# Reordering the set-up loads, the first projections and the start of loop 1 in a hybrid attention kernel

**Profiler page.** One profiled execution on the slowest core, in us unless ns is written; L12 is line 12 of the kernel. 1 busy time (PEld: TensorE's weight loads), 2 busy tenths in 40 slices (PEclk: granted clock), 3 DMA queues, 4 the chain that ended last, 5 costly groups with the idle time before them and its releaser, 6 DMA issues.

```text
span 2698.1 us, 45282 instructions; the slowest of 8 cores (2690.6 to 2698.1 us)
## 1 busy us (share of the span) xinstructions
PE 2272.1 (84%) x14541; PEld 1080.0 (40%) x14541; DVE 1508.2 (56%) x3259; ACT 1760.0 (65%) x2012; POOL 212.6 (8%) x263
## 2 busy tenths in 40 slices
PE   1789999999999999999989657888887778878883
PEld 1442222233233333333323135666565665555551
DVE  3435768566666746666653345555555115656666
ACT  2659788888788888888878556666665114444442
POOL 1240000000000000000000011111111001011010
PEclk9889999999999999999999878989898868888886
DMA  8319000000000020000020433333332703434432
GB/s 190 122 34 141 1 1 1 1 1 1 1 1 1 24 41 8 26 13 20 1 63 3 113 90 93 96 95 95 94 95 64 216 21 87 118 98 114 118 96 77
DMA packets 53835, 166.68 MB, mean 62 GB/s; under 512 B 5223, under 2 KB 5224, under 8 KB 53608
## 3 DMA queue, kind: packets, MB, share of 16 engines
q0 software_dynamic: 24560, 68.60, 14.3%
q1 hardware_dynamic: 29048, 95.18, 10.0%
HBM read 144.28 MB, written 44.04 MB: 70 GB/s over the span
## 4 chain that ended last, share of the span: by engine, by line
PE 59%; DVE 19%; issue 12%; ACT 6%; DMA 2%; DVEq 1%; POOL 0%; ACTq 0%; POOLq 0%; SPq 0%
PE psA L734 10%; PE psB L712 9%; PE psB L745 7%; PE psB L746 7%; PE psB L694 5%; PE psB L1473 4%; DVE BIG L1403 3%; PE psA L426 3%; PE psA L1781 3%; DVE SCR L1236 2%; PE psB L1756 2%; DVE SCR L1407 2%; DMA BIG<-ind 2%; DVE WA L1382 1%; PE psA L1108 1%
## 5 line engine op out<-in xcount | busy, mean ns | idle before, releaser
L778 ACT ACTIVATE BIG<-psA,negC 128x1024 bf16<-128x1024 f32 x1024 | 1124.5, 1118 | 205.1 <-PE psA L734 203.3
L745 PE MATMUL psB<-BIG,WA 128*128 128x512 bf16 x1024 | 392.9, 384 | 24.2 <-DVE SCR L815 23.7
L734 PE MATMUL psA<-BIG,WA 64*128 64x512 bf16 x2048 | 402.1, 389 | 9.1 <-ACT BIG L778 3.4
L746 PE MATMUL psB<-BIG,WA 128*128 128x512 bf16 x1024 | 391.4, 382 | 0.0
L734 PEld LDWEIGHTS psA<-BIG,WA 64*128 64x128 bf16 x2048 | 100.6, 93 | 451.3 <-issue 451.3
L823 DVE RECIPROCAL SCR<-SCR 64x128 f32<-64x128 f32 x256 | 231.9, 929 | 5.3
L1145 ACT ACTIVATE SCB<-SCR 128x1024 bf16<-128x1024 f32 x96 | 101.2, 1054 | 148.0 <-DVE SCR L1236 101.2
L1764 ACT ACTIVATE WA<-psB,isig 128x512 bf16<-128x512 f32 x64 | 43.7, 682 | 233.0 <-PE psB L1756 233.0
L842 DVE CAST BIG<-psB 128x512 bf16<-128x512 f32 x66 | 45.6, 692 | 213.1 <-PE psB L694 213.1
L745 PEld LDWEIGHTS psB<-BIG,WA 128*128 128x128 bf16 x1024 | 100.4, 98 | 160.7 <-issue 71.8
L1473 PE MATMUL psB<-BIG 128*128 128x256 bf16 x1024 | 152.0, 313 | 14.5 <-ACT BIG L1539 14.5
(11 more groups left out here) (264 smaller groups left out, 3116.8 us busy)
## 6 DMA issues: line engine op xcount, KB each, us to landing
SCR<-bet POOLq DMA_DIRECT2D x64, 512.0 KB, 6.7
SCR<-x SPq DMA_DIRECT2D x56, 512.0 KB, 4.2
xres<-SCR SPq DMA_DIRECT2D x32, 512.0 KB, 2.6
SCR<-xres SPq DMA_DIRECT2D x32, 512.0 KB, 4.0
xout<-SCR SPq DMA_DIRECT2D x32, 512.0 KB, 2.8
m_d<-BIG SPq DMA_DIRECT2D x3, 2048.0 KB, 7.7
BIG<-m_d POOLq DMA_DIRECT2D x3, 2048.0 KB, 11.7
BIG<-wq POOLq DMA_DIRECT2D x4, 1024.0 KB, 34.0
```

The lines of the kernel that those rows point to most:

```text
L734: ins = t.matmul(psA[:, (n % 2) * 1024 + a * 512:(n % 2) * 1024 + (a + 1) * 512], latT[a * 64:(a + 1) * 64, kt * 128:(kt + 1) * 128], qTp[ ...
L745: t.matmul(psB[:, 0:512], LAv[:, kt, 64:192], p[:, 0:512], start=(kt == 0), stop=(kt == NKT - 1))
L746: t.matmul(psB[:, 512:1024], LAv[:, kt, 0:128], p[:, 512:1024], start=(kt == 0), stop=(kt == NKT - 1)).then_inc(S["at_pv"], 1)
L778: s.activation(PT[:, (n % 4) * 1024:(n % 4 + 1) * 1024], psA[:, (n % 2) * 1024:(n % 2 + 1) * 1024], AF.Exp, bias=negC[:, n // NKT:n // NKT ...
```

**Old kernel.**

| what | value |
|---|---|
| time, median of 3 (lowest to highest) | 2699.72 us (2698.22 to 2812.96) |
| profiled execution: time, span of the slowest core | 2699.66 us, 2698.1 us |
| spans of the 8 cores | 2690.6 to 2698.1 us |
| PE / ACT / DVE / POOL busy | 84% / 65% / 56% / 8% |
| DMA engines over the span | mean 62 GB/s |
| load of the query weight, from issue to landing | 34.0 us, median of its 4 parts |
| attention's matmuls of the scores: begin, last reciprocal of the attention | 190.17 us, 1532.1 us |

**Task.**

```python
x = x + attn_a(layernorm(x))   # 8 heads of 256, keys and values from one 64-wide latent
x = x + ffn(layernorm(x))      # routed spline FFN, with a layernorm of its own inside
x = x + attn_b(layernorm(x))   # h_t = h_{t-1} A^T + x_t B^T, y_t = h_t C^T; A, B, C spectrally normalized
x = x + ffn(layernorm(x))      # same FFN, same weights
# attn_a:
q = (x @ Wq.T).reshape(b, t, 8, 256);  lat = x @ Wkv_down.T
k = (lat @ Wk_up.T).reshape(...);      v = (lat @ Wv_up.T).reshape(...)
out = softmax(q @ k^T / 16) @ v;       return out @ Wo.T
```

**Modification.** The three small constants' loads go ahead of the key and query weights on GpSimd's queue. The eight heads of the folding stand in steps 6 and 7 in place of 4 to 7, and the first six projections in steps 8 to 13 in place of 7 to 12. The ten normalizing steps of the last strip leave the attention's loop and stand in loop 1 at k = 0, behind the first group's residual addition. The output product of group g waits, for even g, for the strips of its own block, and the input loads of groups 0 and 1 no longer wait for the last strip; that of group 2 does.

```diff
--- before.py
+++ after.py
@@ -256,8 +256,8 @@
         NSTEP = 17
         SET_V = {-1: 0, 1: 1, 2: 2, 4: 3}
         SET_P = {1: 1, 4: 3}
-        PROJ = {7: 0, 8: 1, 9: 2, 10: 3, 11: 4, 12: 5, 14: 6, 16: 7}
-        WQ_STEP = {4: (0, 1), 5: (2, 3), 6: (4, 5), 7: (6, 7)}
+        PROJ = {8: 0, 9: 1, 10: 2, 11: 3, 12: 4, 13: 5, 14: 6, 16: 7}
+        WQ_STEP = {6: (0, 1, 2, 3), 7: (4, 5, 6, 7)}
         qTp = BIG2[:, 0:4 * T]
         OTp = BIG2[:, 4 * T:8 * T]
         WQN = BIG2[:, 16384:32768]
@@ -304,13 +304,13 @@
 
         def pool_front_loads(g):
             g.dma_start(out=idn_b[:], in_=I["idn"]).then_inc(S["id_ld"], 16)
+            pool_setup_loads(g)
             g.dma_start(out=wkn, in_=I["wku"]).then_inc(S["wk_ld"], 16)
             for q in range(4):
                 g.dma_start(out=WQN[:, q * 4096:(q + 1) * 4096].rearrange("p (c n) -> p c n", c=4),
                             in_=I["wq"].rearrange("(c p) n -> p c n", p=128)[:, q * 4:(q + 1) * 4, :]
                             ).then_inc(S[f"wq_ld{q}"], 16)
             g.dma_start(out=WKVB, in_=I["wkvT"]).then_inc(S["kv_ld"], 16)
-            pool_setup_loads(g)
             g.dma_start(out=wvn, in_=I["wvu"]).then_inc(S["wv_ld"], 16)
 
         def pool_front(g):
@@ -910,7 +910,7 @@
                     dve_out(v, n // NKT - 1)
                 if n in E_OF:
                     dve_item(v, E_OF[n])
-                if n in N_OF:
+                if n in N_OF and N_OF[n][0] < NST - 1:
                     dve_norm(v, *N_OF[n])
                 if n in D_OF:
                     dve_spec_dot(v, *D_OF[n])
@@ -1031,13 +1031,15 @@
                 y.wait_ge(S["pw_st"], 80)
                 y.wait_ge(S["fb_p"], XU_LAST + 1)
                 y.dma_start(out=gam_t, in_=I["gam"]).then_inc(S["gb_ld"], 16)
-                y.wait_ge(S["at_ov"], NOV * NST)
             else:
                 y.wait_ge(S["lc_a"], 2 * NG)
                 y.wait_ge(S["ks_p"], 3)
                 for z in range(SLOTS):
                     y.wait_ge(S[f"rs_st{z}"], 16 * len(range(z, 2 * NG, SLOTS)))
             for g in range(3):
+                if app == 0 and g == 2:
+
+                    y.wait_ge(S["at_ov"], NOV * NST)
                 load(g)
             for g in range(NG):
                 store(g)
@@ -1409,8 +1411,8 @@
 
 
         def pe_wo(t, g, a):
-            if g == 0 and a == 0:
-                t.wait_ge(S["at_ov"], NOV * NST)
+            if g % 2 == 0 and a == 0:
+                t.wait_ge(S["at_ov"], NOV * (2 * g + 4))
             if a:
                 t.wait_ge(S["x2_v"], 2 * g + 1)
             elif g >= 2:
@@ -1608,6 +1610,9 @@
             v.wait_ge(S["gb_ld"], 16)
             v.wait_ge(S["pw_st"], 80)
             for k in range(-1, NG + 2):
+                if k == 0:
+                    for j in range(10):
+                        dve_norm(v, NST - 1, j)
                 if ok(k):
                     dve_sc(v, 0, k)
                 if ok(k - 1):
```

**Outcome.** The kernel now needs 1.7% less time.

| | before | after |
|---|---|---|
| time, median | 2698.97 us (4 runs) | 2653.81 us (4 runs, lowest 2651.34) |
| ratio, 95% interval | | 0.9831 (0.9809 to 0.9853) |
| spans of the 8 cores in the profiled execution | 2690.6 to 2698.1 us | 2644.8 to 2649.8 us |

What follows compares the result with a forecast made beforehand. The prediction took chains, not an engine's total, to bound the kernel where the change acts. 21 us in the front (19 + 2) plus 12 us at loop 1 (15.5 less 3 given back) made 33 us: 2666 us, range 2648 to 2686.

Steps and rivals of the forecast that it cites:

- a step of the front: First input stage: one step without a projection fewer before the attention, worth 2 us.
- the start of loop 1: Between attention and loop 1: group 0's two residual additions move to about 1528.5 and 1533.6 us, 15.5 us sooner.
- the give-back: Start of loop 1: the 9 us normalization before the score copy meets 6 us free on VectorE; 3 us lost, 12 stay.
- The stall behind the small loads: First input stage: TensorE's 29.5 us wait goes, input tiles then limit at 3.2 us each; projections begin near 77, 19 us sooner.
- The attention and the rest keep their pace: Attention, between the two gains: it keeps its pace, and both gains lie on the chain that sets the end.
- the strongest way to the other side: Attention or first loop iterations: weight loads and spectral matrices pushed in, or late normalization starving the loop; 2710 us, slower 0.02.

**Why the prediction was right, and where its sizes were off.**

The forecast was 2666 us with a range of 2648 to 2686; 2653.8 us was measured. Both mechanisms and the place of both gains were right; the gain was 45 us and not 33 us, because two terms of the gain were too small (a step of the front, the start of loop 1) and a third, the give-back, was taken off and did not occur.

**The stall behind the small loads.** The prediction said that TensorE's 29.5 us wait for a 1 KB indicator matrix, queued behind the query weight, would go, but that only 19 us of it would come through, since the input tiles would then be the limit at 3.2 us a tile, with the first projection near 77 us. It came at 77.1 us (mean of 8 cores; 96.8 before), and the tiles arrived every 3.4 us. The mechanism was right, but that the number fits so closely is in part luck: tile 13, which the forecast put at 56 us, was taken at 53.9 us, and from there to the first projection it took 23.3 us and not 21. The removed stall is the main cause of the gain in the front: with these three loads moved and nothing else, the kernel took 2678.3 us, and the attention began 21.2 us sooner.

**One step without a projection fewer.** The prediction gave it 2 us. With the steps changed alone the attention began 4.9 us sooner, and from the first projection to the attention it is 87.8 us now where it was 92.8 us. The step that failed is the size of this term; 2 us is what TensorE waited in that step (2.04 us), and no more was counted, as far as the prediction shows. The step without a projection took 4.0 us, and the 16 products behind it 4.76 us instead of 3.62 us; the granted clock over these 9 us was 0.81. Beside the moved loads the new steps brought the first projection 1.2 us later (77.1 against 75.9 us with the loads moved alone) and saved 4.7 us behind it.

**The start of loop 1 without the load and the normalization.** The prediction had the two residual additions of group 0 15.5 us sooner; they came 17.3 and 18.9 us sooner. The step that failed is that its marks (1528.5 and 1533.6 us) kept the 3.6 us which each output product takes at the low clock: they stand 5.1 us apart, as before. In the kernel before TensorE had idled 9.8 and 7.3 us ahead of them; released by block, the first follows the attention at once, the second after 1.5 us, and each takes 1.9 us. The two gains of 1.7 us explain the difference. With the last strip's normalization put back ahead of the first addition, TensorE idled 9.9 us, the second product took 3.57 us again, and the kernel took 2663.9 us, 10 us above the kernel after.

**What the late normalization gives back.** The prediction took 3 us off for it, because the normalization (9 us) is longer than the 6 us that VectorE stood free ahead of the score copy (the copy of the FFN's routing scores out of PSUM). That step was wrong. The score copy is not what the next residual addition waits for. In the kernel before, VectorE stood idle for another 4.73 us behind the copy:

```profile
1564.76 1.23 DVE L1236 SCALAR_TENSOR_TENSOR SCR<-psA,SCR 128x1024 f32<-128x1024 f32 x1 [4.73 <-PE psA L1423]
```

So it is free for 11.1 us from the end of group 0's layernorm to the first addition of group 1, but for the 0.3 us copy, and that addition waits for TensorE's output product. The normalization measured 8.2 us and fits. With the eight reciprocals cut to a sixteenth of their columns the score copy came 2.2 us sooner and the addition no sooner (22.0 us behind the attention against 21.6). With the reciprocals doubled the normalization took 8.4 us more and the addition came 5.9 us later: the room is as large as the normalization and 2.5 us more.

**The attention and the rest keep their pace.** Right: the attention lasts 1332.2 us before and 1332.3 after, and the strongest way to the other side, weight loads and spectral matrices pushed into it or a first loop starved by the late normalization, didn't happen. From the first product with W_B (the recurrence's input matrix, in group 0) to the end it is 1089.4 us before and 1087.9 us after.

In sum: 24.7 us ahead of the attention (21 forecast) and 19.5 us between it and the first product with W_B (12 forecast); the remaining 1.4 us of the span has no cause shown. The main cause of the outcome is that two in-order waits were taken off TensorE's path, one for a small load queued behind large ones (21.2 us of span with the loads moved alone), and one for the last strip's normalization and the input load chained to it (18.5 us of span with loop 1 changed alone).

The Trainium skill, in "DMA: Bandwidth & Descriptors", section "Two DMAs through the same engine are not ordered", says that within one queue of one DMA engine descriptors start in order. The trace agrees as far as it shows it: issued at 7.5 us behind the query weight, the 1 KB load landed 46.8 us later; issued at 3.5 us ahead of that weight, it landed 9.5 us later, and TensorE no longer waited for it.

**What to carry to other kernels.**

Look for the smallest loads that an in-order engine waits for and see what is ahead of them in their queue: moving three of them ahead of a 4 MB weight was worth 21 us of 2699 here and cost nothing that these runs show. When a stage begins with a wait for "everything of the stage before", split it by block, and put the last piece of the old stage into the first hole of the new one; measure that hole to the next instruction whose inputs are ready late, not to the next small one. When a wait ahead of matmuls goes, count the clock too: the products behind 7.3 to 9.9 us of idle time ran at half speed here, and that part comes back with the wait.

**What the runs showed of the hardware that was not expected.**

The low clock is not tied to a whole block of matmuls. Group 1's first output product (eight 128x512 matmuls, 3.57 us at the low clock and 1.89 us at the full one) takes 1.89 us on five cores of the kernel after, 1.67 us on two (with one record missing) and 2.71 us on one. On that one the granted clock was 0.50 until the group began and 0.70 over the group, so it rose inside it. With loop 1 changed alone the group takes 2.6 to 2.7 us on five of eight cores. The next addition follows it, from 20.9 to 22.6 us behind the attention's end. So the same code scatters by 1.7 us between cores at such a place, and a difference of that size on one core isn't evidence.
